# Attention stage of a vision tower in one kernel: row scores that wait per head, maxima turned and broadcast in one later step, last products by head

## The chip, the cores and the metric

One Trainium2 chip; the same program runs on its 8 cores, each with one image of the batch and its own copy of the weights. The metric is the device time in microseconds (us) of the slowest core, from launch to end.

## What is computed

One image (3 x 64 x 64) becomes 256 tokens of 192 features; then come one attention layer with 12 heads of 16 and one feed-forward layer whose weights and activations are rounded to 8 bits. Cut to what matters here:

```python
h = tok(x)                                   # 256 x 192 per image
q, k, v = split(layernorm(h) @ w_qkv.T + b)  # 12 heads of 16
p = softmax(q * 16**-0.5 @ k.T + 1.0)
h = h + (p @ v) @ w_out.T + b_out
u = gelu(layernorm(h) @ quant(W1).T + b1)    # quant: scale = max|W| / 127
u = clip(round(u / s_gelu), -128, 127) * s_gelu
y = u @ quant(W2).T + b2
h = h + clip(round(y / s_out), -128, 127) * s_out
```

## The kernel before

Tokens lie in two tiles of 128 rows. Each engine has its own program written out by hand, and they meet only at semaphores, so the order on an engine is the order of the code. TensorE's results go to 8 PSUM banks. `plan` gives each stage a bank and a use number; `claim` makes TensorE wait until the use before was freed, `take` makes a reader wait for the result, `free` gives the bank back, and `read` waits until a given use was freed.

The tokeniser and the first layer norm end near 25 us. `projections` (L439) makes the query and key features in four pieces n = 0 to 3: 0 and 1 queries, 2 and 3 keys, of heads 0 to 5 and 6 to 11. ScalarE adds the bias (L722, tile `HL`), VectorE writes the rounding rest (L910).

Attention is a pipeline over steps T = 0 to 8 with the six pairs of heads (L539 on TensorE, L726 on ScalarE, L956 on VectorE):
- `spread_heads(T)` (L463) spreads pair T; ScalarE copies queries `Q1` and, with one copy per head, keys `KK` (L729 to L733).
- `row_scores(T-1)` (L492), two matmuls per head; VectorE takes their row maxima (`row_max`, L945, tile `shift`).
- `shift_queries(T-2)` (L473) turns the maxima, VectorE adds them to the queries (L959, tile `QS`).
- `scores(T-2)` (L502); ScalarE takes the exponential (L748, L752, tile `prob`).
- `weigh(g, t)` (L520): products of probabilities and values for group g of four heads and key tile t, one matmul for each head, each into its own 32 partitions of PSUM, so into its own 32-column strip of the array. Heads 8 to 11 are group 2. The sums are copied to `osum`, turned by `turn(g)` (L530), normalised by VectorE (`normalise_heads`, L951 and L952), turned back (`heads_turned`, L577), copied by ScalarE to `oT` and projected (`project_out`, L582).

When what happens is set by a few constants:

```python
        WEIGH_AT = {4: 0, 6: 1, 8: 2}
        TURN_AT = {7: 0, 8: 1}
        MAX_AT = 3
```

The largest weights of the feed-forward layer, for its scales, go beside this: VectorE reduces slices (`largest`, L855) and columns (L922, `topmax`), TensorE turns the column maxima (L563, bank 7, at the end of step 3), VectorE reduces them (L927, L928), TensorE broadcasts them (L548, step 4), VectorE makes the scales (L931 to L935), and GpSimd rounds the weights (L326, L329) and then adds the output bias to the residual (L334, tile `hidb`). L590 and L594 put `hidb` into the two output banks. `project_out` adds the projection to them in two halves, c = 0 for heads 0 to 7 and c = 1 for heads 8 to 11.

After the second layer norm the up-projection gives six features tiles `gel` (L769, gelu on ScalarE). VectorE (L998) or, for tiles 1 and 3, GpSimd (L339) quantises them to `gel8`, VectorE casts them to `qg` (L1006), and TensorE adds the down-projection (L627). The order is written out in `QUANT_STEPS` (step 0 quantises, step 1 casts).

Of the kernel before, what the change touches and what calls it, by code (L numbers as in the profile page):

```python
# [28 lines left out]
P = 128  # L29
# [3 lines left out]
D = 3 * E  # L33
# [48 lines left out]
def vit_layer(nc, a, out):  # L82
    with ExitStack() as ctx:
# [111 lines left out]
        plan(7, "maxB")  # L195
        for s in range(PAIRS):
            plan(s % 2, "qk", s)
            plan(4, "qs", s)
            for j in range(2):
                plan(2 + j, "rows", s, j)  # L200
                plan(5 + j, "scores", s, j)
# [3 lines left out]
        LAG_ROWS, LAG_SCORES = 1, 2  # L205
        WEIGH_AT = {4: 0, 6: 1, 8: 2}
        TURN_AT = {7: 0, 8: 1}
        STEPS = PAIRS + 3
        MAX_AT = 3
# [34 lines left out]
        absmax, scales_ready = sem("absmax"), sem("scales_ready")  # L244
        top_ready, small_zero = sem("largest_by_row_ready"), sem("rows_of_largest_zero")
        w_rounded, quantised = sem("ffn_rounded"), sem("ffn_quantised")
        in8, in8_by_pool = sem("features_quantised"), sem("features_quantised_by_pool")
        in_bf16 = sem("quantised_features_ready")
# [23 lines left out]
        def _(pool):  # L272
# [50 lines left out]

            pool.wait_ge(scales_ready, 1)
# [5 lines left out]

            for t in range(TT):
                read(pool, "h", t)
            pool.wait_ge(loaded["owt"], 16)
            gp.tensor_tensor(hidb[:], hid[:], owt[:, O_BO:O_BO + D].unsqueeze(1).to_broadcast([P, TT, D]),  # L334
                             ALU.add).then_inc(hidb_ready, 1)
# [7 lines left out]
        def _(pe):  # L343
# [142 lines left out]
            def row_scores(s):  # L486

                read(pe, "qk", s)
                for j in range(2):
                    o = claim("rows", s, j)  # L490
# [33 lines left out]

            def turn(g):
# [13 lines left out]
            for T in range(STEPS):  # L539
# [4 lines left out]
                if T == MAX_AT + 1:  # L544
                    pe.wait_ge(consts, 2)
                    pe.wait_ge(small_zero, 1)
                    read(pe, "maxT")
                    filled(mm(claim("maxB")[:, 0:2], ones[:], small[:, 2:4], start=True, stop=True), "maxB")  # L548
# [12 lines left out]
                if T == MAX_AT:  # L561
                    pe.wait_ge(top_ready, 1)
                    filled(nc.tensor.transpose(claim("maxT")[0:2, 0:P], topmax[:], ident), "maxT")  # L563
                if T - 1 in WEIGH_AT and T != STEPS - 2:
                    weigh(WEIGH_AT[T - 1], 1)
                if T in WEIGH_AT:
                    weigh(WEIGH_AT[T], 0)
                    if T == STEPS - 1:
                        weigh(WEIGH_AT[T], 1)
                if T == STEPS - 1:  # L570
                    turn(1)
# [15 lines left out]

            outs = [claim("out", t)[:, 0:D] for t in range(TT)]
            pe.wait_ge(hidb_ready, 1)
            mm(outs[0], ident, hidb[:, 0, :], start=True, stop=False)  # L590
            turn(2)
            read(pe, "o", 1)
            heads_turned("oTA", 0, P)
            mm(outs[1], ident, hidb[:, 1, :], start=True, stop=False)  # L594
            read(pe, "o", 2)
            heads_turned("oTD", 1, E)
            read(pe, "oTA")
            project_out(0, P)
# [33 lines left out]
        def _(act):  # L632
# [89 lines left out]
            for n in (0, 2, 1, 3):  # L722
                nc.scalar.activation(HL[0:HALF, n, 0, :], take(act, "proj", n)[0:HALF, 0:N], ACT.Identity,
                                     bias=qkv[0:HALF, Q_B + n:Q_B + n + 1]).then_inc(f_hi, 1)

            for T in range(STEPS):  # L726
                if T < PAIRS:
                    i = take(act, "qk", T)
                    copy(Q1[:, T], i[:, 0:N])  # L729
                    for j in range(2):  # L730
                        r = slice(E * j, E * (j + 1))
                        last = copy(KK[r, T, j], i[r, N:2 * N])
                    free(last, "qk", T)  # L733
                if T - LAG_ROWS - 1 in range(TT):
# [32 lines left out]
            for f in range(FT):  # L767
                i = take(act, "up", f)
                free(nc.scalar.activation(gel[:, f, :], i[:, 0:N], ACT.Gelu, bias=owt[:, O_B1 + f:O_B1 + f + 1]),  # L769
                     "up", f)  # L770

# [5 lines left out]
        def _(dve):  # L777
# [132 lines left out]
            for m, n in enumerate((0, 2, 1, 3)):  # L910
                if m == 2:
                    largest(0, 1)
# [4 lines left out]

            largest(0, 2)
# [37 lines left out]
            for T in range(STEPS):  # L956
# [4 lines left out]
                if T == MAX_AT + 1:  # L961
                    free(v.tensor_copy(scal[:, MAX1:MAX2 + 1], take(dve, "maxB")[:, 0:2]), "maxB")
                if 0 <= T - LAG_ROWS < PAIRS:
                    row_max(T - LAG_ROWS)
                if T == 1:
                    largest(1, 2)
                if T == 2:
                    largest_of_columns()
                if T == MAX_AT:
                    largest_of_all()  # L970
                if T == MAX_AT + 1:
# [23 lines left out]
            for step, f in QUANT_STEPS:  # L995
# [5 lines left out]
                else:  # L1001
                    if f in POOL_F:
# [119 lines left out]
```

## Time and profile before

| | |
|---|---|
| median of 3 runs | 63.84 us (63.62 to 64.21) |
| the profiled execution | 64.24 us |
| its span on the slowest core, core 4 | 62.4 us |
| spans of the 8 cores | 60.1 to 62.4 us |
| busy of the span: TensorE, VectorE, ScalarE, GpSimd | 82%, 67%, 56%, 39% |

The profile is of one execution, on its slowest core. PE is TensorE (its matmuls; PEld its weight loads), DVE VectorE, ACT ScalarE, POOL GpSimd. The span runs from the first to the last instruction of a core; the time also holds what lies around it. A float32 matmul, as in `weigh`, the residual halves and `project_out`, leaves two records for one call. PEclk is the granted clock of TensorE, as a share of 2.4 GHz. Neighbouring instructions of an engine overlap a little, so starts are read against starts.

### The profile page before, as it was taken

The numbers are of one execution on the slowest core, as the hardware profiler recorded it, in microseconds if no ns is written. First come the engines' busy times: TensorE is split into PE (matmuls) and PEld (weight loads), VectorE is DVE, ScalarE is ACT, GpSimd is POOL, SyncE is SP. The second block draws the span as 40 slices with busy tenths as digits, with TensorE's granted clock in tenths as the row PEclk, the third lists the DMA queues.
The fourth block names the chain that finished last, engine by engine and source line by source line (L and its number), as shares of the span: only waits on it lengthen the run. The fifth ranks groups of instructions, "written<-read, shape, count | busy, mean of one in ns | idle before, by whom it ended". The sixth has DMA issues, their size and how long they took to land.

```text
span 62.4 us, 1247 instructions; the slowest of 8 cores (60.1 to 62.4 us)
## 1 busy us (share of the span) xinstructions
PE 51.5 (82%) x427; PEld 35.6 (57%) x429; DVE 41.8 (67%) x127; ACT 35.2 (56%) x90; POOL 24.4 (39%) x37
## 2 busy tenths in 40 slices
PE   0999903999999996995899999999999994998500
PEld 0333703979854534985788786675456833497200
DVE  3448049997690697997995977966607396559750
ACT  5222009762926296579488977856343889395010
POOL 6940008999999400000030302999900000039000
PEclk9999999999999999999999999999999999999999
DMA  0896989999940000000000000000000000000003
GB/s 0 273 218 110 171 262 313 307 334 310 333 181 6 0 0 10 0 0 10 0 0 0 0 0 0 0 0 0 10 0 0 0 0 0 0 0 0 0 11 115
DMA packets 1157, 4.64 MB, mean 74 GB/s; under 512 B 128, under 2 KB 384, under 8 KB 1024
## 3 DMA queue, kind: packets, MB, share of 16 engines
q1 hardware_dynamic: 1152, 4.58, 26.6%
q8 instruction: 3, 0.05, 0.3%
q14 instruction: 2, 0.02, 0.1%
HBM read 4.38 MB, written 0.20 MB: 73 GB/s over the span
## 4 chain that ended last, share of the span: by engine, by line
PE 59%; DMA 12%; DVE 12%; ACT 7%; issue 4%; SPq 1%; DVEq 1%
DMA low<-in_low 12%; PE ps L361 7%; PE ps L520 6%; PE ps L502 5%; PE ps L349 5%; PE ps L463 5%; PE ps L492 5%; DVE qg L1006 2%; PE ps L473 2%; ACT KK L633 2%; ACT gel L769 2%; PE ps L582 2%; DVE gel L998 2%; PE ps L395 2%; PE ps L421 2%
## 5 line engine op out<-in xcount | busy, mean ns | idle before, releaser
L349 PE MATMUL ps<-busy 128*128 128x512 bf16 x34 | 10.1, 442 | 1.6 <-DVE busy L786 1.5
L361 PE MATMUL ps<-xp,pick_row 128*128 128x96 bf16 x126 | 6.2, 206 | 2.5 <-DVE pick_row L796 2.5
L945 DVE TENSOR_REDUCE shift<-ps 128x2 fp32r<-128x512 f32 x12 | 7.7, 685 | 0.5 <-PE ps L492 0.5
L361 PEld LDWEIGHTS ps<-xp,pick_row 128*128 128x128 bf16 x126 | 5.6, 98 | 3.8 <-DVE pick_row L796 3.0
L748 ACT ACTIVATE prob<-ps 128x512 f32<-128x512 f32 x11 | 6.0, 596 | 3.0 <-PE ps L502 3.0
L810 DVE COPY_PREDICATED ps<-upper,ps 128x96 f32<-128x96 int32 (+4 forms) x24 | 6.7, 321 | 1.1 <-PE ps L361 0.8
L349 PEld LDWEIGHTS ps<-busy 128*128 128x128 bf16 x36 | 3.9, 111 | 5.8 <-issue 2.4
L321 POOL TENSOR_TENSOR V<-V,qkv 128x192 f32<-128x192 f32 x2 | 1.2, 596 | 13.5 <-ACT V L633 13.5
L339 POOL TENSOR_SCALAR gel<-gel,scal 128x256 int8<-128x256 f32 x2 | 2.1, 1050 | 10.4 <-ACT gel L769 10.4
L295 POOL TENSOR_SCALAR pick_row<-low,early 128x512 bf16<-128x512 uint8 x2 | 3.8, 1890 | 5.7 <-DVE low L793 5.7
L492 PE MATMUL ps<-KK,Q 128*128 128x256 f32 x24 | 4.2, 297 | 0.6 <-ACT KK L633 0.6
L633 ACT ACTIVATE KK<-ps 64x256 fp32r<-64x256 f32 x12 | 4.5, 372 | 0.1
L520 PE MATMUL ps<-prob,V 128*32 128x256 f32 x48 | 4.4, 390 | 0.0
L502 PE MATMUL ps<-QS,KK 128*128 128x256 f32 x24 | 4.3, 302 | 0.0
L959 DVE TENSOR_TENSOR QS<-ps,Q 128x256 fp32r<-128x256 f32 x6 | 2.5, 425 | 2.5 <-PE ps L473 2.4
L326 POOL TENSOR_SCALAR ffn<-ffn,scal 128x768 f32<-128x768 f32 (+1 forms) x3 | 3.0, 1015 | 3.0 <-DVE scal L932 3.0
L463 PE MATMUL ps<-HL,spread 96*128 96x256 f32 (+1 forms) x24 | 4.1, 298 | 0.0
L502 PEld LDWEIGHTS ps<-QS,KK 128*128 128x128 f32 x24 | 3.2, 189 | 1.2 <-DVE QS L959 1.2
L492 PEld LDWEIGHTS ps<-KK,Q 128*128 128x128 f32 x24 | 3.2, 190 | 0.9 <-ACT KK L633 0.9
L643 ACT ACTIVATE near<-low,early 128x512 bf16<-128x512 uint8 x2 | 1.3, 714 | 4.1 <-DVE low L793 4.1
L855 DVE TENSOR_REDUCE rawmax<-ffn 128x1 f32<-128x512 f32 (+1 forms) x6 | 3.6, 610 | 0.0
L463 PEld LDWEIGHTS ps<-HL,spread 96*128 96x128 f32 (+1 forms) x24 | 3.2, 189 | 0.5 <-issue 0.4
(168 smaller groups left out, 117.7 us busy)
## 6 DMA issues: line engine op xcount, KB each, us to landing
ffn<-in_ffn SPq DMA_DIRECT2D x1, 1344.0 KB, 16.0
tok<-in_tok SPq DMA_DIRECT2D x1, 928.5 KB, 10.5
qkv<-in_qkv SPq DMA_DIRECT2D x1, 674.0 KB, 12.3
low<-in_low SPq DMA_DIRECT2D x1, 512.0 KB, 7.5
early<-in_cst SPq DMA_DIRECT2D x1, 432.0 KB, 3.1
owt<-in_owt SPq DMA_DIRECT2D x1, 388.0 KB, 16.3
out<-yb SPq DMA_DIRECT2D x2, 96.0 KB, 1.7
```

The source lines that it names most:

```text
L295: gp.tensor_scalar(pick_row[:, first * P:end * P], low0[:, (first - FIRST0) * P:(end - FIRST0) * P], cst[:, C_ID_ROW:C_ID_ROW + 1], None, ...
L349: mm(ps[:, bank, :], busy[:, 0:P], busy[:], start=True, stop=True)
L361: last = mm(o[:, (n - first) * P:(n - first) * P + XW], pick_row[:, n * P:(n + 1) * P], xp[:, part, level * XW:(level + 1) * XW], start=(p ...
L463: last = mm(ok, spread[0:rows, k, part, i].rearrange("p h b d -> p (h b d)"), HL[0:rows, n, part, :], start=(part == 0), stop=(part == 1))
L492: last = mm(o[:, t * N:(t + 1) * N], Q1[:, s, t * P:(t + 1) * P], KK[:, s, j, :], start=True, stop=True)
L502: last = mm(o[:, t * N:(t + 1) * N], KK[:, s, j, t * P:(t + 1) * P], QS[:, s, :], start=True, stop=True)
L520: last = mm(ps[r, PV_BANK[g], 0:N], V[:, t, n, :], prob[:, n % 8, t, :], start=(t == 0), stop=(t == TT - 1))
L633: copy = lambda o, i: nc.scalar.activation(o, i, ACT.Copy)
L748: ins = nc.scalar.activation(prob[:, n % 8], i, ACT.Exp, scale=DH ** -0.5)
L810: v.copy_predicated(i[:, :, 0:w], upper[:, level, first:end].unsqueeze(2).to_broadcast([P, end - first, w]), i[:, :, w:2 * w]).then_inc(na ...
L855: v.tensor_reduce(rawmax[:, k, n:n + 1], weights[:, n * w:(n + 1) * w], axis=AX.X, op=ALU.max, apply_absolute_value=True).then_inc(absmax, 1)
L945: free(v.tensor_reduce(shift[:, s % 2, :, c], i.rearrange("p (t k) -> p t k", t=TT), axis=AX.X, op=ALU.max, negate=True), "rows", s, j)
```

## The change

1. `row_scores` waits for the first head's keys by a semaphore of its own (`first_keys`) and for the second head's only ahead of that head.
2. The bias additions of feature piece 3 move behind the first key copies on ScalarE and behind the first row maxima on VectorE; the last weight maximum moves one step later.
3. `MAX_AT` becomes 4. The maxima are turned after `shift_queries` of step 4 and broadcast at the end of the same step, in bank 4; VectorE reduces them behind the shifted queries and makes the scales behind the row maxima of that step.
4. The last products are no longer in step 8. `turn(1)` and the first residual half come first, then `weigh_last`, which goes by pairs of heads; the first projection half comes ahead of the last `heads_turned`.
5. GpSimd adds the bias to the residual ahead of the weight rounding.
6. ScalarE quantises the last `gel` tile, in place of VectorE.

```diff
@@ plan
-        plan(7, "maxB")
+        LAG_ROWS, LAG_SCORES, MAX_AT = 1, 2, 4
         for s in range(PAIRS):
             plan(s % 2, "qk", s)
             plan(4, "qs", s)
+            if s == MAX_AT - LAG_SCORES:
+                plan(4, "maxB")
...
-        WEIGH_AT = {4: 0, 6: 1, 8: 2}
+        WEIGH_AT = {4: 0, 6: 1}
@@ TensorE
             def row_scores(s):
-                read(pe, "qk", s)
                 for j in range(2):
+                    if j == 0:
+                        pe.wait_ge(first_keys, s + 1)
+                    else:
+                        read(pe, "qk", s)
                     o = claim("rows", s, j)
...
+            def weigh_last():
+                claim("pv", 2)
+                for pair in (((0, 0), (1, 0), (0, 1), (1, 1)), ((2, 0), (2, 1), (3, 0), (3, 1))):
+                    for j, t in pair:
+                        n = 8 + j
+                        if n == HEADS - 1 and t == 0:
+                            pe.wait_ge(last_head_begun, 1)
+                        else:
+                            read(pe, "scores", n // 2, n % 2)
+                        last = mm(ps[32 * j:32 * j + 32, PV_BANK[2], 0:N], V[:, t, n, :], prob[:, n % 8, t, :],
+                                  start=(t == 0), stop=(t == TT - 1))
+                filled(last, "pv", 2)
...
-                if T == MAX_AT + 1:
-                    pe.wait_ge(consts, 2)
-                    pe.wait_ge(small_zero, 1)
-                    read(pe, "maxT")
-                    filled(mm(claim("maxB")[:, 0:2], ones[:], small[:, 2:4], start=True, stop=True), "maxB")
+                if T == MAX_AT:
+                    pe.wait_ge(top_ready, 1)
+                    filled(nc.tensor.transpose(claim("maxT")[0:2, 0:P], topmax[:], ident), "maxT")
...
                 if T == MAX_AT:
-                    pe.wait_ge(top_ready, 1)
-                    filled(nc.tensor.transpose(claim("maxT")[0:2, 0:P], topmax[:], ident), "maxT")
+                    pe.wait_ge(consts, 2)
+                    pe.wait_ge(small_zero, 1)
+                    read(pe, "maxT")
+                    filled(mm(claim("maxB")[:, 0:2], ones[:], small[:, 2:4], start=True, stop=True), "maxB")
...
                 if T in WEIGH_AT:
                     weigh(WEIGH_AT[T], 0)
-                    if T == STEPS - 1:
-                        weigh(WEIGH_AT[T], 1)
-                if T == STEPS - 1:
-                    turn(1)
...
+            turn(1)
             outs = [claim("out", t)[:, 0:D] for t in range(TT)]
             pe.wait_ge(hidb_ready, 1)
             mm(outs[0], ident, hidb[:, 0, :], start=True, stop=False)
-            turn(2)
+            weigh_last()
             read(pe, "o", 1)
             heads_turned("oTA", 0, P)
             mm(outs[1], ident, hidb[:, 1, :], start=True, stop=False)
+            turn(2)
+            read(pe, "oTA")
+            project_out(0, P)
             read(pe, "o", 2)
             heads_turned("oTD", 1, E)
-            read(pe, "oTA")
-            project_out(0, P)
@@ ScalarE
-            for n in (0, 2, 1, 3):
+            for n in (0, 2, 1):
+                features_hi(n)
...
                         last = copy(KK[r, T, j], i[r, N:2 * N])
+                        if j == 0:
+                            last.then_inc(first_keys, 1)
                     free(last, "qk", T)
+                if T == 0:
+                    features_hi(3)
...
+            read(act, "up", FT - 1)
+            nc.scalar.activation(gel8[:, FT - 1, :], gel[:, FT - 1, :], ACT.Copy,
+                                 scale=scal[:, I_GELU:I_GELU + 1]).then_inc(in8_by_scalar, 1)
@@ VectorE
-                if T == MAX_AT + 1:
-                    free(v.tensor_copy(scal[:, MAX1:MAX2 + 1], take(dve, "maxB")[:, 0:2]), "maxB")
+                if T == MAX_AT:
+                    largest_of_all()
                 if 0 <= T - LAG_ROWS < PAIRS:
                     row_max(T - LAG_ROWS)
                 if T == 1:
+                    features_lo(3, 3)
+                if T == 2:
                     largest(1, 2)
-                if T == 2:
                     largest_of_columns()
                 if T == MAX_AT:
-                    largest_of_all()
-                if T == MAX_AT + 1:
+                    free(v.tensor_copy(scal[:, MAX1:MAX2 + 1], take(dve, "maxB")[:, 0:2]), "maxB")
                     read(dve, "maxB")
                     scales()
...
-QUANT_STEPS = ((0, 0), (1, 0), (0, 2), (1, 2), (1, 1), (0, 4), (1, 4), (1, 3), (0, 5), (1, 5))
+QUANT_STEPS = ((0, 0), (1, 0), (0, 2), (1, 2), (1, 1), (0, 4), (1, 4), (1, 3), (1, 5))
```

The order of instructions at two places, before and in the change; line numbers are those of each kernel. First VectorE around the third and fourth shifted queries (`QS`), before:

```order
L945 TENSOR_REDUCE shift<-ps 128x2 x2
L927 TENSOR_REDUCE small<-ps 2x1
L928 TENSOR_SCALAR small<-tok,small 2x2
L959 TENSOR_TENSOR QS<-ps,Q 128x256
L962 COPY scal<-ps 128x2
L945 TENSOR_REDUCE shift<-ps 128x2 x2
L931 TENSOR_SCALAR scal<-scal 128x2
L932 RECIPROCAL scal<-scal 128x2
L934 COPY scal<-owt 128x2
L935 RECIPROCAL scal<-scal 128x2
L959 TENSOR_TENSOR QS<-ps,Q 128x256
```

and in the change:

```order
L975 TENSOR_REDUCE shift<-ps 128x2 x2
L989 TENSOR_TENSOR QS<-ps,Q 128x256
L957 TENSOR_REDUCE small<-ps 2x1
L958 TENSOR_SCALAR small<-tok,small 2x2
L975 TENSOR_REDUCE shift<-ps 128x2 x2
L1001 COPY scal<-ps 128x2
L961 TENSOR_SCALAR scal<-scal 128x2
L962 RECIPROCAL scal<-scal 128x2
L964 COPY scal<-owt 128x2
L965 RECIPROCAL scal<-scal 128x2
L989 TENSOR_TENSOR QS<-ps,Q 128x256
```

The two reductions of the turned maxima (`small`) now follow the shifted queries and precede the row maxima (`shift`) of the same step; the copy and the scales (`scal`) follow those maxima without a break. Then TensorE from the last scores to the output projection, before (the x8 of `prob,V` are the last products, `tok,osum` the turns of groups 1 and 2, `hidb,tok` the residual halves, `tok,oN` the heads turned back):

```order
L502 MATMUL ps<-QS,KK 128x256 x4
L520 MATMUL ps<-prob,V 32x256 x8
L530 MATMUL ps<-tok,osum 128x128 x2
L590 MATMUL ps<-hidb,tok 128x192
L530 MATMUL ps<-tok,osum 128x128 x2
L577 MATMUL ps<-tok,oN 128x128 x2
L594 MATMUL ps<-hidb,tok 128x192
L577 MATMUL ps<-tok,oN 64x128 x2
L582 MATMUL ps<-owt,oT 128x192 x4
```

and in the change:

```order
L507 MATMUL ps<-QS,KK 128x256 x4
L549 MATMUL ps<-tok,osum 128x128 x2
L606 MATMUL ps<-hidb,tok 128x192
L540 MATMUL ps<-prob,V 32x256 x8
L592 MATMUL ps<-tok,oN 128x128 x2
L610 MATMUL ps<-hidb,tok 128x192
L549 MATMUL ps<-tok,osum 128x128 x2
L597 MATMUL ps<-owt,oT 128x192 x2
L592 MATMUL ps<-tok,oN 64x128 x2
L597 MATMUL ps<-owt,oT 128x192 x2
```

The turn of group 1 and the first residual half stand ahead of the last products, and the first half of the projection stands between the turn of group 2 and the last heads turned back.

## Rows read from the trace of the kernel before

**Rows 1.** The page: its first line and the chain that ended last, by engine.

```profile
span 62.4 us, 1247 instructions; the slowest of 8 cores (60.1 to 62.4 us)
...
PE 59%; DMA 12%; DVE 12%; ACT 7%; issue 4%; SPq 1%; DVEq 1%
```

**Rows 2.** The chain in order of time (start us, us, what).

```profile
28.39 0.39 ACT KK L633
...
28.82 0.74 PE ps L492 x4
...
34.62 0.34 ACT V L633
...
35.10 0.27 PE ps L563
```

**Rows 3.** Timeline of VectorE, 34 to 41.5 us (start us, us, ... [idle before <-releaser]).

```profile
34.08 1.28 DVE L945 TENSOR_REDUCE shift<-ps 128x2 fp32r<-128x512 f32 x2
35.41 0.28 DVE L927 TENSOR_REDUCE small<-ps 2x1 f32<-2x128 f32 x1
35.72 0.22 DVE L928 TENSOR_SCALAR small<-tok,small 2x2 f32<-2x2 f32 x1
...
36.93 1.29 DVE L945 TENSOR_REDUCE shift<-ps 128x2 fp32r<-128x512 f32 x2 [0.19 <-PE ps L492]
...
38.59 0.17 DVE L935 RECIPROCAL scal<-scal 128x2 f32<-128x2 f32 x1
39.06 0.42 DVE L959 TENSOR_TENSOR QS<-ps,Q 128x256 fp32r<-128x256 f32 x1 [0.30 <-PE ps L473]
39.40 1.28 DVE L945 TENSOR_REDUCE shift<-ps 128x2 fp32r<-128x512 f32 x2
41.25 0.42 DVE L959 TENSOR_TENSOR QS<-ps,Q 128x256 fp32r<-128x256 f32 x1 [0.57 <-PE ps L473]
```

**Rows 4.** Timeline of TensorE, 40 to 50 us.

```profile
40.78 0.43 PE L473 MATMUL ps<-id_r,shift 128*128 128x128 f32 x2
...
44.82 1.85 PE L520 MATMUL ps<-prob,V 128*32 128x256 f32 x16
46.59 0.44 PE L530 MATMUL ps<-tok,osum 128*128 128x128 f32 x2
...
47.20 0.44 PE L530 MATMUL ps<-tok,osum 128*128 128x128 f32 x2
...
48.57 1.57 PE L582 MATMUL ps<-owt,oT 128*128 128x192 f32 x8
```

**Rows 5.** Timeline of VectorE, 49 to 59 us.

```profile
49.85 0.69 DVE L861 BATCH_NORM_STATS2 stats<-ps 128x6 f32<-128x192 f32 x2 [0.97 <-PE ps L582]
...
57.49 0.61 DVE L1006 CAST qg<-gel 128x256 bf16<-128x256 int8 x2
...
58.40 0.29 DVE L1006 CAST qg<-gel 128x256 bf16<-128x256 int8 x1
```

**Rows 6.** Timeline of ScalarE, 46 to 57 us.

```profile
46.76 0.38 ACT L633 ACTIVATE osum<-ps 128x256 f32<-128x256 f32 x1 [0.92 <-PE ps L520]
...
48.71 0.38 ACT L633 ACTIVATE oT<-ps 64x256 f32<-64x256 f32 x1 [0.19 <-PE ps L577]
...
54.72 2.30 ACT L769 ACTIVATE gel<-ps,owt 128x256 f32<-128x256 f32 x6 [1.13 <-PE ps L616]
```

**Rows 7.** Timeline of TensorE in windows under 0.1 us, at 37.6, 38.0, 46.5.

```profile
37.53 0.42 PE L520 MATMUL ps<-prob,V 128*32 128x256 f32 x4
...
37.77 0.40 PE L520 MATMUL ps<-prob,V 128*32 128x256 f32 x4
...
46.28 0.38 PE L520 MATMUL ps<-prob,V 128*32 128x256 f32 x1
```

**Rows 8.** The page's costliest groups: GpSimd's quantisation of features.

```profile
L339 POOL TENSOR_SCALAR gel<-gel,scal 128x256 int8<-128x256 f32 x2 | 2.1, 1050 | 10.4 <-ACT gel L769 10.4
```

**Rows 9.** Core 0, 55.0 to 60.7 us: busy PE, PEld, DVE, ACT, POOL; then PEclk.

```profile
55.00:60.70 5.70, 1.76 (x15) 0.93 (x13) 3.09 (x10) 0.74 (x2) 1.05 (x2) 0.82 0.10 35
```

More of the change, by code:

```diff
@@ L204, in vit_layer @@
             plan(PV_BANK[g], "pv", g)
-        LAG_ROWS, LAG_SCORES = 1, 2
-        WEIGH_AT = {4: 0, 6: 1, 8: 2}
+        WEIGH_AT = {4: 0, 6: 1}
         TURN_AT = {7: 0, 8: 1}
         STEPS = PAIRS + 3
-        MAX_AT = 3
         plan(7, "o", 0)
@@ L244, in vit_layer @@
         absmax, scales_ready = sem("absmax"), sem("scales_ready")
+        first_keys = sem("first_heads_keys_ready")
         top_ready, small_zero = sem("largest_by_row_ready"), sem("rows_of_largest_zero")
@@ L247, in vit_layer @@
         in8, in8_by_pool = sem("features_quantised"), sem("features_quantised_by_pool")
+        in8_by_scalar = sem("last_features_quantised_by_scalar")
         in_bf16 = sem("quantised_features_ready")
@@ L322, in _ @@
                     "p (h d) -> p h d", h=HEADS), ALU.add).then_inc(values_ready, 1)
+            for t in range(TT):
+                read(pool, "h", t)
+            pool.wait_ge(loaded["owt"], 16)
+            gp.tensor_tensor(hidb[:], hid[:], owt[:, O_BO:O_BO + D].unsqueeze(1).to_broadcast([P, TT, D]),
+                             ALU.add).then_inc(hidb_ready, 1)
             pool.wait_ge(scales_ready, 1)
@@ L329, in _ @@
                 gp.tensor_scalar(w, u, -MAGIC, 1.0, ALU.add, ALU.mult).then_inc(quantised, 1)
[L331 to L335, printed above, removed]
             for f in POOL_F:
@@ L719, in _, with features_hi @@
             hi_parts("x", XA, XD, x_hi)
-            for n in (0, 2, 1, 3):
+            def features_hi(n):
                 nc.scalar.activation(HL[0:HALF, n, 0, :], take(act, "proj", n)[0:HALF, 0:N], ACT.Identity,
                                      bias=qkv[0:HALF, Q_B + n:Q_B + n + 1]).then_inc(f_hi, 1)
+            for n in (0, 2, 1):
+                features_hi(n)
             for T in range(STEPS):
@@ L907, in _, with features_lo @@
             largest(1, 1)
-            for m, n in enumerate((0, 2, 1, 3)):
-                if m == 2:
-                    largest(0, 1)
+            def features_lo(m, n):
                 i = take(dve, "proj", n)[0:HALF, 0:N]
@@ L916, in _ @@
                                             HL[0:HALF, n, 0, :].bitcast(F32), ALU.add, ALU.subtract), "proj", n)
+            features_lo(0, 0)
+            features_lo(1, 2)
+            largest(0, 1)
+            features_lo(2, 1)
             largest(0, 2)
@@ L1001, in _ @@
                 else:
-                    if f in POOL_F:
+                    if f == FT - 1:
+                        dve.wait_ge(in8_by_scalar, 1)
+                    elif f in POOL_F:
                         dve.wait_ge(in8_by_pool, POOL_F.index(f) + 1)
```

## The prediction

> **What bounds the kernel now.** I read the page first: all eight cores do the same work, the slowest has a span of 62.4 us, and the chain that ended last is TensorE for 59% and VectorE for 12% [rows 1]. Its DMA share lies ahead of the stages that change. The profiled execution took 64.24 us, so 1.84 us lie outside the span; it was 0.40 us slower than the median of 63.84 us. I work on its clock and take the difference over to the median.
>
> Then the chain in order of time, the timelines of VectorE, TensorE and ScalarE from 34 to 59 us, and narrow windows on TensorE. Four places matter. The chain shows the row scores of the first pair starting at 28.82, just after ScalarE's second key copy (28.39 for 0.39), and the transpose of the column maxima at 35.10, just after the copy of the values (34.62 for 0.34), which frees its bank [rows 2]. From 39 us on VectorE and TensorE pass the ball: row maxima, turn, shifted queries [rows 3, 4]. The last products of probabilities and values are 16 records from 44.82, and everything up to the output projection hangs behind them [rows 4]. The end goes from one VectorE instruction to the next [rows 5].
>
> **Part 1: row scores wait per head.** The first head's keys are ready when its copy ends, at 28.39, and no longer when the second head's does, at 28.78. So the first row scores start 0.39 earlier, at 28.43 for 28.82 [rows 2]. The second head's still start at 28.82; but VectorE needs 0.64 for one row maximum (1.28 for two [rows 3]), so it finds the second bank full. The fourth bias addition leaves its place ahead of the first query copy and comes behind the first key copies; its counterpart on VectorE comes behind the first row maxima, in place of a weight maximum. Their reader is the query spread of the fourth pair, some four microseconds later, so the cost is nil; without that cover it would be one copy, 0.39. Gain 0.39 (bounds: nothing, if the next stage waits the longer, and 0.39).
>
> **Part 2: maxima turned and broadcast in one step.** Two things go: TensorE's wait for the values' copy, and two small VectorE instructions ahead of the third shifted queries. Everything before is 0.39 earlier, so the third row maxima end at 34.08 + 1.28 - 0.39 = 34.97 [rows 3]. A turn starts 0.10 after the maxima (39.40 + 1.28 = 40.68, TensorE 40.78) and the queries follow 0.47 later (41.25) [rows 3, 4]. Now: turn 35.07, queries 35.54 to 35.96. On VectorE the reduction of the turned maxima now stands behind these, ahead of the fourth row maxima: 35.41 to 35.94 before, 0.53 [rows 3]. As neighbours on VectorE overlap by some 0.07 (queries at 39.06 for 0.42, maxima at 39.40), the fourth row maxima start near 36.42 and end at 37.71. Before: 36.93 + 1.29 = 38.22. The copy and the four scale instructions now follow in one piece. The last ended at 38.59 + 0.17 = 38.76, 0.54 behind the maxima; the copy adds one such 0.17. Less the overlap, VectorE is free for the fourth queries at 37.71 + 0.54 + 0.17 - 0.07 = 38.35, for 39.06 before [rows 3]: 0.71 earlier in all, of which 0.32 are part 2's. TensorE has fewer waits there and arrives at about the same time. From there the round trip repeats unchanged (39.06 to 41.25 is 2.19), as does the rest of the stage. Bounds of part 2: nothing, if TensorE's order decides again, and 0.53, if the reductions fell into idle time altogether. I take 0.32.
>
> The bias added to the residual moves ahead of the weight rounding on GpSimd. That engine's rounded weights are ready long before the up-projection; nil.
>
> **Part 3: the tail.** Before, TensorE waited in the last products for the exponentials, then turned group 1 and added the first residual half (46.59 to 47.20, 0.61 with a short wait), then turned group 2 as soon as ScalarE had copied it (46.76 + 0.38 = 47.14) [rows 4, 6]. Now turn and residual come first, under the exponentials, and the products start at 44.82 - 0.71 + 0.61 = 44.72. All exponentials are there soon after.
>
> What the eight products then cost is the open question. Each writes one 32-column strip and leaves two records. In a group of four on four strips all four first records start together at 37.53, and the four second ones from 37.77: strips run beside each other, and a strip needs some 0.23 per record [rows 7]. So if strips are independent queues, the eight products need two rounds: the last record starts at 44.72 + 0.69 = 45.41, its result is there 0.38 later, at 45.79, and the next full-width matmul starts 0.31 behind it (46.28, 46.59) [rows 4, 7], at 45.72. ScalarE copies the group 0.10 behind the result (46.66, 46.76), 45.89 to 46.27. Behind the products stand the first heads' transposes and the second residual half, like pieces, 0.61 again, so the turn of group 2 starts at 46.33 for 47.20: 0.87 earlier.
>
> Before, the first projection half stood behind the last transposes: four calls from 48.57 to 50.14, so two took some 0.65 and the second half could not begin before 49.22, although its operand was copied at 48.71 + 0.38 = 49.09 [rows 4, 6]. Now the first half is done while VectorE normalises group 2, and the second half follows the copy: 49.09 - 0.87 + 0.04 = 48.26 for 49.22, less 0.96. So the statistics start near 48.89 for 49.85 [rows 5]; ScalarE's table, which loads behind that copy, moves by 0.87 and still comes in time. Of the 0.96, 0.25 are part 3's. Bounds of part 3: a gain of 0.35 (the wait in 0.61 taken out), and a loss of 0.67 by the first rival.
>
> **Part 4: the last quantisation goes to ScalarE.** VectorE's last cast starts at 58.40, because a quantisation stands between it and the cast pair at 57.49 for 0.61 [rows 5]. Without it, it starts near 58.03, by the same overlap of 0.07: 0.37 less. ScalarE ends its six gelus at 54.72 + 2.30 = 57.02 [rows 6]. One more instruction costs it 0.38 by that row; at worst it is as slow as GpSimd's same work, 1.05 [rows 8], and ends at 58.07, which takes some 0.1 of the gain. Gain 0.37 (bounds 0.27 and 0.40).
>
> **Sum.** 0.39 + 0.32 + 0.25 + 0.37 = 1.33. The profiled execution's 64.24 becomes 62.91; the median's 63.84 becomes 62.51, say 62.5.
>
> **The rivals.**
> - Held-up strips, 63.4. The new order gives strips 0, 1, 0, 1, 2, 2, 3, 3, where before it was 0, 1, 2, 3, 0, 1, 2, 3. If a call to a strip that is at work holds back all calls behind it, the products start at 0, at 0.46 (second of strips 0 and 1, first of 2), at 0.92 (second of 2, first of 3) and at 1.38, and the last record at 1.61 for 0.69: 0.92 more. That gives 62.5 + 0.92 = 63.4. For it: before, two calls hardly ever meet on a busy strip, so no row excludes it. Against it: a second record that waits 0.23 for its own strip does not hold up the next strip's first [rows 7].
>  The Trainium skill (TensorE: Matmul & The Clock Gate, The mechanism) says that matmuls start and end strictly in program order, which would bring this case about; the rows fit that rule between calls but not between a call's second record and the next call's first.
> - Half held up, 62.95. If a call is only held back until its strip has begun the second record before it, strips 2 and 3 run about one pair of records late: 0.46 more.
> - The waits come back, 62.9. If the earlier start or the removed small instructions only lengthen a later wait, 0.3 to 0.4 of parts 1 and 2 is gone. For it: before, the fourth queries came 0.84 after their maxima (38.22, 39.06), the fifth only 0.57 (40.68, 41.25), so TensorE's own queue decided there [rows 3]. Against it: the changed order takes a transpose out of that queue.
> - Clock, slower, 65.9. In the last 5.7 us of core 0 the granted clock was 0.82 of 2.4 GHz, with TensorE at work for 1.76 of them [rows 9], so part of that stretch ran at 1.2. The change adds gaps on TensorE. If the clock fell ahead of the last products, these (1.85) and the projection (1.57) would take twice as long [rows 4]: 3.42 more, less 1.33, is 2.09 slower than now. It decides from the point where 1.3 us of chained matmuls run at the low level. Against it: TensorE is at work there for far more of the time than in that last stretch.
> - The change doing nothing would need the first head's wait to be met by the second copy; the new semaphore stands on the first copy, so I give it no chance of its own.
>
> **How the numbers follow.** Independent strips 0.50 (62.5), held up 0.27 (63.4), half held up 0.09 (62.95), waits back 0.08 (62.9), slower 0.06 (65.9, or a smaller loss of its kind). The range goes from 62.1, with every bound on the good side (0.39 + 0.53 + 0.35 + 0.40 = 1.67, so 62.17), to 63.6, the held-up case and 0.2 for the spread of medians; it leaves out the clock case and some tails. The likeliest case alone is 62.2 to 62.8. A measurement tells about 1% from no change, that is below 63.2 or above 64.5. Faster by over 1%: 0.49 of the first case, 0.05 of the second, 0.15 of the next two: 0.69. Within 1%: 0.26. Slower: 0.05.
>
> **What would show it.** Right: the first row scores at the end of the first key copy; the fourth queries on VectorE 0.7 earlier, counted from the first query copy; eight products whose last record starts 0.7 behind the first; the second projection half waiting for ScalarE; three casts in a row at the end. Held-up strips would show as first records of strips 2 and 3 more than 0.4 behind those of 0 and 1. The forecast is wrong if the fourth queries are less than 0.5 earlier, if the last cast waits for ScalarE, or if the granted clock falls before the up-projection.

## The result, and the profile after

The changed kernel takes 63.03 us (median of 4 runs, 62.84 to 63.33), beside 63.88 us (63.62 to 64.21) for the kernel before on the same chip: a ratio of 0.9855 [0.9815, 0.9895], 0.85 us at the medians. Run again later (e12, below) the two gave 62.97 and 64.02. Every time here is of fast runs alone: now and then an execution of any of these kernels, the one before too, falls into a slower state, of 65.5 to 70.8 us here. The forecast was 62.5 us, in a range of 62.1 to 63.6.

The page's first line and its chain by engine, for [rows 1]:

```profile
span 61.4 us, 1255 instructions; the slowest of 8 cores (59.2 to 61.4 us)
...
PE 63%; DMA 12%; DVE 11%; ACT 4%; issue 4%; SPq 1%; DVEq 1%
```

ScalarE's share of the chain fell from 7% to 4%. The chain in order of time, for [rows 2]:

```profile
28.06 0.27 ACT KK L650
...
28.37 0.91 PE ps L497 x4
...
37.53 0.68 PE ps L465 x4
38.21 0.17 PE ps L475 x2
```

The row scores of the first pair now start while the second key copy is still running. ScalarE's copies of the fourth pair and of the values (33.56 to 34.96 before), and the wait of the maxima's transpose behind them, are gone from the chain. The last two lines stand just ahead of the fourth shifted queries: TensorE's query spread and the turn behind it. They were on the chain before too, at 38.17 and 38.85, so TensorE's queue was already the later one there.

VectorE, for [rows 3] and, behind the dots, [rows 5]:

```profile
33.66 1.28 DVE L975 TENSOR_REDUCE shift<-ps 128x2 fp32r<-128x512 f32 x2
35.49 0.42 DVE L989 TENSOR_TENSOR QS<-ps,Q 128x256 fp32r<-128x256 f32 x1 [0.55 <-PE ps L475]
35.84 0.27 DVE L957 TENSOR_REDUCE small<-ps 2x1 f32<-2x128 f32 x1
36.14 0.22 DVE L958 TENSOR_SCALAR small<-tok,small 2x2 f32<-2x2 f32 x1
36.28 1.27 DVE L975 TENSOR_REDUCE shift<-ps 128x2 fp32r<-128x512 f32 x2
...
38.11 0.17 DVE L965 RECIPROCAL scal<-scal 128x2 f32<-128x2 f32 x1
38.42 0.42 DVE L989 TENSOR_TENSOR QS<-ps,Q 128x256 fp32r<-128x256 f32 x1
...
49.13 0.69 DVE L889 BATCH_NORM_STATS2 stats<-ps 128x6 f32<-128x192 f32 x2 [0.88 <-PE ps L597]
...
56.76 0.81 DVE L1038 CAST qg<-gel 128x256 bf16<-128x256 int8 x3
```

The reductions of the maxima stand behind the third shifted queries (35.49), as the order said; at the end three casts run in a row. VectorE is done with the scales at 38.28, yet the fourth queries start at 38.42.

TensorE, for [rows 4]:

```profile
37.46 0.75 PE L465 MATMUL ps<-HL,spread 96*128 96x256 f32 x4
38.04 0.34 PE L475 MATMUL ps<-id_r,shift 128*128 128x128 f32 x2
...
44.13 0.44 PE L549 MATMUL ps<-tok,osum 128*128 128x128 f32 x2
44.40 0.49 PE L606 MATMUL ps<-hidb,tok 128*128 128x192 f32 x2
44.82 1.20 PE L540 MATMUL ps<-prob,V 128*32 128x256 f32 x16
45.95 0.44 PE L592 MATMUL ps<-tok,oN 128*128 128x128 f32 x2
...
46.56 0.44 PE L549 MATMUL ps<-tok,osum 128*128 128x128 f32 x2
46.87 0.92 PE L597 MATMUL ps<-owt,oT 128*128 128x192 f32 x4
...
48.50 0.92 PE L597 MATMUL ps<-owt,oT 128*128 128x192 f32 x4 [0.47 <-ACT oT L650]
```

The eight products go in 1.13 us to the next full-width matmul (44.82 to 45.95), and the second projection half waits for ScalarE's copy. The new `gel` quantisation on ScalarE (timeline of ScalarE, for [rows 6]):

```profile
53.99 2.30 ACT L793 ACTIVATE gel<-ps,owt 128x256 f32<-128x256 f32 x6 [1.12 <-PE ps L633]
56.33 0.51 ACT L797 ACTIVATE gel<-gel,scal 128x256 int8<-128x256 f32 x1
```

It ends at 56.84 and takes 0.51, for 0.38 assumed.

**Where the gain arises.** I count moments from the start of the first query copy (27.73 before, 27.68 after), since everything ahead of it is unchanged. So counted they repeat within 0.02 us between the two runs of the changed kernel, ten times finer than the times of whole runs.

| Moment, us from the first query copy | before | after | gain | forecast |
|---|---|---|---|---|
| first row scores | 1.09 | 0.69 | 0.40 | 0.39 |
| third shifted queries | 8.43 | 7.81 | 0.62 | 0.62 |
| fourth shifted queries | 11.33 | 10.74 | 0.59 | 0.71 |
| turn of group 2 | 19.47 | 18.88 | 0.59 | 0.87 |
| statistics of the residual | 22.12 | 21.45 | 0.67 | 0.96 |
| first output scaling (`y`) | 31.32 | 30.25 | 1.07 | 1.33 |

The chain gained 1.07; the medians show 0.85 and 1.05 in the two measurements. Of the forecast's 1.33, 0.26 did not come, and all of it was missing by the statistics.

### The profile page after: what moved, and what is told of

It is laid out like the page before. It is cut to its first block, busy times and chain, and to the rows that moved or that the text cites. A ratio compares the mean times of both kernels' runs of the same rounds, so it can differ in the third digit from the quotient of the medians.

```text
span 61.4 us, 1255 instructions; the slowest of 8 cores (59.2 to 61.4 us)
## 1 busy us (share of the span) xinstructions
PE 51.6 (84%) x429; PEld 35.8 (58%) x429; DVE 41.3 (67%) x126; ACT 35.5 (58%) x91; POOL 24.4 (40%) x37
## 4 chain that ended last, share of the span: by engine, by line
PE 63%; DMA 12%; DVE 11%; ACT 4%; issue 4%; SPq 1%; DVEq 1%
DMA low<-in_low 12%; PE ps L363 7%; PE ps L507 7%; PE ps L497 6%; PE ps L351 5%; PE ps L465 5%; PE ps L525 4%; PE ps L475 3%; PE ps L597 2%; ACT gel L793 2%; PE ps L540 2%; DVE qg L1038 2%; PE ps L397 2%; PE ps L423 2%; DVE gel L1028 1%
## 5 line engine op out<-in xcount | busy, mean ns | idle before, releaser
L351 PE MATMUL ps<-busy 128*128 128x512 bf16 x36 | 11.0, 454 | 1.5 <-DVE busy L814 1.5
L889 DVE BATCH_NORM_STATS2 stats<-ps 128x6 f32<-128x192 f32 x4 | 1.4, 366 | 2.9 <-PE ps L423 2.0
```

Of the source, the lines that this page charges most:

```text
L351: mm(ps[:, bank, :], busy[:, 0:P], busy[:], start=True, stop=True)
```

## The experiments

Each kernel is the changed one with one edit. All moments below count from the first query copy, as in the table; "end" is the first output scaling, 30.25 in the changed kernel.

### The two waits that the forecast was sure of

**e1_wait_both**: the wait for the first head's keys is undone.

```diff
                     if j == 0:
-                        pe.wait_ge(first_keys, s + 1)
-                    else:
                         read(pe, "qk", s)
```

> The changed kernel, but the first head's row scores wait for both key copies again (all else kept). Theory (the wait is worth 0.39): first row scores 1.08 us behind the first query copy in place of 0.69, the fourth shifted queries of VectorE 0.39 later, the time 0.39 us above the changed kernel, ratio to the kernel before near 0.992. Rival (the wait only comes back at TensorE's queue in the next steps): row scores later, but the fourth shifted queries less than 0.15 later, ratio 0.986.

63.36 us (before in the same measurement: 64.04), ratio 0.9893 [0.9842, 0.9943]. The row scores start at 1.10, 0.41 late, and the later moments of the table are 0.36 to 0.38 late, the end at 30.61. Part 1 is worth 0.36 to 0.41, and nearly all of it reaches the end.

**e7_quantise_back**: the last quantisation on VectorE again.

```diff
-            nc.scalar.activation(gel8[:, FT - 1, :], gel[:, FT - 1, :], ACT.Copy,
-                                 scale=scal[:, I_GELU:I_GELU + 1]).then_inc(in8_by_scalar, 1)
...
-QUANT_STEPS = (..., (1, 4), (1, 3), (1, 5))
+QUANT_STEPS = (..., (1, 4), (1, 3), (0, 5), (1, 5))
```

> The changed kernel with the last feature tile quantised by VectorE again. Theory (the cast's place on VectorE decides): first output scaling, at 30.25 from the first query copy in the changed kernel, 0.37 to 0.40 later. Rival (GpSimd's second quantisation decides the end of the casts): within 0.1.

One execution, 63.68 us. Everything up to the gelus is unchanged (21.44 at the statistics); the end comes at 30.62, 0.37 later. Its VectorE rows:

```profile
57.39 0.34 DVE L1024 TENSOR_SCALAR gel<-gel,scal 128x256 int8<-128x256 f32 x1
...
58.41 0.42 DVE L1034 TENSOR_SCALAR y<-ps,scal 128x192 int8<-128x192 f32 x1 [0.35 <-PE ps L644]
```

### The strips, where the main rival stood

**e2_strip_runs** and **e3_strip_round**: the eight last products in two other orders of strips, 0,0,1,1,2,2,3,3 and 0,1,2,3,0,1,2,3.

```diff
-                for pair in (((0, 0), (1, 0), (0, 1), (1, 1)), ((2, 0), (2, 1), (3, 0), (3, 1))):
+                for pair in (((0, 0), (0, 1), (1, 0), (1, 1)), ((2, 0), (2, 1), (3, 0), (3, 1))):
+                for pair in (((0, 0), (1, 0), (2, 0), (3, 0)), ((0, 1), (1, 1), (2, 1), (3, 1))):
```

(The first line with a plus is e2, the second e3.)

> The changed kernel with the last products in strips 0, 0, 1, 1, 2, 2, 3, 3 in place of 0, 1, 0, 1, 2, 2, 3, 3. Theory (each strip is a queue of its own that takes at least two calls): the 16 records still take 1.2 us. Rival (a call to a busy strip holds back all behind it): first records of strips 1, 2 and 3 start 0.46 us after one another, 16 records take over 2.0 us, and the time rises by 0.8.

> The changed kernel with the last products in strips 0, 1, 2, 3, 0, 1, 2, 3. The changed kernel took 1.13 us from their start to the next full-width matmul where 1.00 was forecast. Theory (the 0.13 are lost because the strips' second calls come behind each other's weight loads, by the order): 1.00 to 1.05 here. Rival (the 0.13 are part of any eight calls, or a wait for the last exponential): 1.13 again.

One execution each, 63.33 and 63.11 us. Neither order moves anything (ends 30.25 and 30.26). TensorE in e2, the last line from a narrow window at 45.0:

```profile
44.94 1.20 PE L540 MATMUL ps<-prob,V 128*32 128x256 f32 x16
46.08 0.44 PE L592 MATMUL ps<-tok,oN 128*128 128x128 f32 x2
...
44.94 0.43 PE L540 MATMUL ps<-prob,V 128*32 128x256 f32 x3
```

It is 1.14 to the next full-width matmul, in e3 too. In e2 the second call already meets a busy strip, and six more stand behind it; it costs nothing. Three first records start together at 44.94, though in the order second calls to busy strips stand between them. The held-up rivals fall, and the 0.13 over the forecast's 1.00 is not the order's either. The Trainium skill (TensorE: Matmul & The Clock Gate, The mechanism) has matmuls start and end strictly in program order. By it e2 would have been the slowest order; here the measurement decides, and calls to different strips passed each other.

### GpSimd's residual sum, costed at nothing

**e4_residual_late**: GpSimd adds the bias to the residual behind the weight rounding again.

```diff
-            gp.tensor_tensor(hidb[:], hid[:], ..., ALU.add).then_inc(hidb_ready, 1)
...
+            gp.tensor_tensor(hidb[:], hid[:], ..., ALU.add).then_inc(hidb_ready, 1)
```

> The changed kernel, but GpSimd adds the bias to the residual behind the weight rounding again. The forecast took this move for nil. Theory now: the changed TensorE order wants the sum at 44.4 us, and GpSimd, which ends its rounding at 43.8, would have it at 44.8; so TensorE waits 0.4 us ahead of the first residual half and the time is 0.4 above the changed kernel, ratio near 0.992. Rival (nil as forecast): the exponentials or the copies hide it, ratio 0.986.

63.58 us, ratio to before 0.9934 [0.9893, 0.9974]; the end at 30.79, 0.54 late. GpSimd, then TensorE (two timelines):

```profile
43.82 1.00 POOL L336 TENSOR_TENSOR hidb<-hid,owt 128x384 f32<-128x384 f32 x1
```

```profile
44.96 0.56 PE L606 MATMUL ps<-hidb,tok 128*128 128x192 f32 x2 [0.37 <-POOL hidb L336]
45.45 1.09 PE L540 MATMUL ps<-prob,V 128*32 128x256 f32 x16
46.48 0.44 PE L592 MATMUL ps<-tok,oN 128*128 128x128 f32 x2
```

The residual half now stands ahead of the last products in TensorE's queue, and its operand is only ready at 44.82. Without the move part 3 would have been a loss of 0.46 (its 0.08, from e6 below, less 0.54): the forecast's "nil" looked at the weights that were delayed, and not at who now needs the sum earlier.

The same rows explain the 0.13. Started 0.62 later, counted from the first query copy, with all exponentials there, the sixteen records take 1.09 and the next matmul follows 1.03 behind their start, near the forecast's 1.00. In the changed kernel ScalarE and the products meet (windows of 0.1 us or less; first ScalarE at 44.5, then TensorE at 44.80 and at 44.93):

```profile
44.54 0.38 ACT L776 ACTIVATE prob<-ps 128x256 f32<-128x256 f32 x1
```

```profile
44.82 0.43 PE L540 MATMUL ps<-prob,V 128*32 128x256 f32 x3
...
44.82 0.56 PE L540 MATMUL ps<-prob,V 128*32 128x256 f32 x4
```

Three strips start at 44.82; the fourth's first record ends 0.13 behind theirs, because the first exponential of head 11 is ready at 44.92 and not before.

### The maxima

**e5_maxima_back**: turn, broadcast, reductions and scales of the maxima back in their old places (`MAX_AT` 3, bank 7).

```diff
+        plan(7, "maxB")
-        LAG_ROWS, LAG_SCORES, MAX_AT = 1, 2, 4
+        LAG_ROWS, LAG_SCORES, MAX_AT = 1, 2, 3
...
-                if T == MAX_AT:
-                    largest_of_all()
+                if T == MAX_AT + 1:
+                    free(v.tensor_copy(scal[:, MAX1:MAX2 + 1], take(dve, "maxB")[:, 0:2]), "maxB")
```

> The changed kernel with the old turn and broadcast of the maxima (steps 3 and 4, old places on VectorE), the rest kept. All times count from the first query copy, where the changed kernel has the third shifted queries at 7.81, the fourth at 10.74. Forecast's theory: the fourth come 0.32 later, at 11.06. Theory now (TensorE's own queue took a part of the gain): third 0.25 later, fourth 0.20 later, near 10.95, and the last output scaling 0.2 later. Rival (the move is worth nothing): both within 0.05.

One execution, 63.92 us: the fourth shifted queries at 11.65, 0.91 late and far outside both expectations. VectorE and, in the second fence, GpSimd:

```profile
35.23 0.88 DVE L957 TENSOR_SCALAR small<-tok,small 2x2 f32<-2x2 f32 x1
36.04 0.41 DVE L988 TENSOR_TENSOR QS<-ps,Q 128x256 fp32r<-128x256 f32 x1
```

```profile
35.10 1.00 POOL L328 TENSOR_TENSOR hidb<-hid,owt 128x384 f32<-128x384 f32 x1
```

A multiplication of two by two numbers takes 0.88 for 0.22 [rows 3]. GpSimd's residual sum, which the change put there, ends at 36.10 and VectorE's instruction at 36.11. That was a theory from one coincidence, so two kernels tested it.

**e10_maxima_and_residual_back**: e5 and e4 together, so that GpSimd is idle there.

> The old maxima of the fifth run, and GpSimd's residual sum behind the weight rounding as before. There the fourth shifted queries came at 11.65, 0.91 late, with VectorE's two-number multiplication of the maxima at 0.88 us in place of 0.22 beside GpSimd's residual sum. Theory (the two engines collide): the multiplication takes 0.22 again, the fourth queries come near 10.95, 0.2 behind the changed kernel; the tail waits for the residual as in the fourth run. Rival (the old order itself costs it): 0.88 and 11.6 again.

One execution, 64.30 us. VectorE:

```profile
35.88 0.22 DVE L957 TENSOR_SCALAR small<-tok,small 2x2 f32<-2x2 f32 x1
```

0.22 again, and the fourth queries at 10.99: 0.25 late, which is what part 2 is worth by itself at that place (e4, the changed kernel with GpSimd's sum moved back alone, has them at 10.75).

**e11_residual_in_halves**: e5 with GpSimd's sum as two instructions of half the width.

```diff
-            gp.tensor_tensor(hidb[:], hid[:], owt[:, O_BO:O_BO + D].unsqueeze(1)..., ALU.add)
+            for t in range(TT):
+                gp.tensor_tensor(hidb[:, t, :], hid[:, t, :], owt[:, O_BO:O_BO + D], ALU.add)
...
-            pe.wait_ge(hidb_ready, 1)
+            pe.wait_ge(hidb_ready, 2)
```

> The old maxima of the fifth run with GpSimd's residual sum in place, but as two instructions of half the size. Theory (VectorE's instruction waits until GpSimd's running instruction ends): the multiplication starts 0.13 into the first half and takes some 0.4 to 0.5 in place of 0.88. Rival (it waits until GpSimd is idle): 0.9 or more; rival (it runs at a lower rate all along): 0.88 again.

One execution, 63.54 us. VectorE, then GpSimd:

```profile
35.12 0.48 DVE L958 TENSOR_SCALAR small<-tok,small 2x2 f32<-2x2 f32 x1
```

```profile
34.99 1.15 POOL L329 TENSOR_TENSOR hidb<-hid,owt 128x192 f32<-128x192 f32 x2
```

0.48: VectorE waits for the GpSimd instruction that is running (in a narrow window the first half takes 0.60 and ends at 35.59, the multiplication at 35.60), not for GpSimd's work as a whole. The fourth queries come at 11.24.

### An attempt to win the missing part

**e8_turn_first**: TensorE turns the fourth pair's maxima ahead of the query spread of step 5, to take away what VectorE waits for at 38.28.

```diff
-                if T < PAIRS:
+                if T < PAIRS and T != 5:
                     spread_heads(T)
...
+                if T == 5:
+                    spread_heads(T)
```

> The changed kernel, but in step 5 TensorE turns the fourth pair's maxima ahead of the sixth pair's spread (in the changed kernel it does the spread first, 0.58 us, while the maxima are ready). Theory (TensorE's queue holds the fourth shifted queries, VectorE is free 0.2 earlier): fourth queries at 10.54 in place of 10.74 from the first query copy and everything behind 0.2 earlier, time 0.2 below the changed kernel. Rival (the scales on VectorE decide): 10.70 or later and the same time.

63.03 us, ratio 0.9852 [0.9805, 0.9899]: the same as the changed kernel. VectorE:

```profile
37.91 0.42 DVE L991 TENSOR_TENSOR QS<-ps,Q 128x256 fp32r<-128x256 f32 x1
38.69 1.29 DVE L977 TENSOR_REDUCE shift<-ps 128x2 fp32r<-128x512 f32 x2 [0.35 <-PE ps L497]
```

The fourth queries come 0.20 earlier (10.54), directly behind the scales: so the spread did hold them. But the next pair's row scores stand behind the spread, their maxima wait 0.35, and the fifth queries are 0.23 late (13.16), as is the end (30.48). The wait was only handed on.

### The tail

**e6_tail_back**: order of the tail as before (last products in step 8, then turns and residual, all of the projection last), the rest of the change kept.

```diff
-        WEIGH_AT = {4: 0, 6: 1}
+        WEIGH_AT = {4: 0, 6: 1, 8: 2}
...
+                    if T == STEPS - 1:
+                        weigh(WEIGH_AT[T], 1)
+                if T == STEPS - 1:
+                    turn(1)
...
-            turn(1)
...
-            weigh_last()
+            turn(2)
...
-            turn(2)
-            read(pe, "oTA")
-            project_out(0, P)
             read(pe, "o", 2)
             heads_turned("oTD", 1, E)
+            read(pe, "oTA")
+            project_out(0, P)
```

> The changed kernel with the old tail (last products by key tile right behind the last scores, then turn and first residual half; first projection half behind the last transposes), the rest kept. From the first query copy the changed kernel turns group 2 at 18.88 and starts the last statistics at 21.45. Forecast's theory: turn 0.16 later, statistics 0.25 later. Theory now: turn and residual only filled the wait for the exponentials, so the turn comes at the same time (within 0.03), and only the projection half counts, statistics 0.09 later.

One execution, 62.91 us. The turn of group 2 comes at 18.89, for 18.88 in the changed kernel, and the statistics at 21.53, 0.08 late. Its TensorE rows:

```profile
43.88 1.85 PE L525 MATMUL ps<-prob,V 128*32 128x256 f32 x16
45.66 0.44 PE L549 MATMUL ps<-tok,osum 128*128 128x128 f32 x2
...
46.27 0.44 PE L549 MATMUL ps<-tok,osum 128*128 128x128 f32 x2
...
47.63 1.57 PE L601 MATMUL ps<-owt,oT 128*128 128x192 f32 x8
```

The old products spend 1.78 us (43.88 to 45.66), 0.75 more than the 1.03 of e4, and this is waiting for exponentials; the change fills that wait with the turn and the residual half. But the products end at the same moment either way, because head 11's products start with the first of its two exponentials and then need their four records (table below). Only the projection half ahead of the last transposes gains: 0.08.

**e9_tail_new**: in step 7 the first residual half and the last scores come ahead of the second key tile's products of group 1. The last products follow these directly; the turn of group 1 and the second residual half come behind them, and the whole projection last.

```diff
                 if T == STEPS - 2:
                     turn(0)
-                    weigh(WEIGH_AT[T - 1], 1)
+                    outs = [claim("out", t)[:, 0:D] for t in range(TT)]
+                    pe.wait_ge(hidb_ready, 1)
+                    mm(outs[0], ident, hidb[:, 0, :], start=True, stop=False)
...
                     scores(s)
+                if T == STEPS - 2:
+                    weigh(WEIGH_AT[T - 1], 1)
...
+            weigh_last()
             turn(1)
...
-            mm(outs[0], ident, hidb[:, 0, :], start=True, stop=False)
-            weigh_last()
+            mm(outs[1], ident, hidb[:, 1, :], start=True, stop=False)
+            turn(2)
             read(pe, "o", 1)
             heads_turned("oTA", 0, P)
-            mm(outs[1], ident, hidb[:, 1, :], start=True, stop=False)
-            turn(2)
+            read(pe, "o", 2)
+            heads_turned("oTD", 1, E)
             read(pe, "oTA")
             project_out(0, P)
-            read(pe, "o", 2)
-            heads_turned("oTD", 1, E)
```

> The changed kernel with another tail: in step 7 the first residual half and the last scores come ahead of the second key tile's products of group 1, the last products follow these without a full-width matmul between, then come turn of group 1, second residual half, turn of group 2, both transposes, both projection halves. Theory (head 11's exponential, ready 0.15 after the last products begin, and TensorE's full queue set the tail): last exponentials 0.24 earlier, statistics at 21.2 in place of 21.45 from the first query copy, time 0.2 below the changed kernel. Rival (turning group 1 later puts VectorE's normalising and ScalarE's copies into the chain): statistics at 21.45 or later.

62.75 us, ratio 0.9797 [0.9753, 0.9841]. The turn of group 2 is 0.24 earlier than in the changed kernel (18.64), the statistics (21.29) and the end (30.09) 0.16. TensorE:

```profile
43.13 0.74 PE L507 MATMUL ps<-QS,KK 128*128 128x256 f32 x4
...
44.26 1.39 PE L540 MATMUL ps<-prob,V 128*32 128x256 f32 x16
45.58 0.44 PE L549 MATMUL ps<-tok,osum 128*128 128x128 f32 x2
...
46.18 0.44 PE L549 MATMUL ps<-tok,osum 128*128 128x128 f32 x2
...
47.55 1.57 PE L601 MATMUL ps<-owt,oT 128*128 128x192 f32 x8
```

The last scores start 0.24 earlier (15.59 for 15.83 from the first query copy), and with them head 11's exponentials and the turn. That the products themselves start 0.42 earlier (16.72 for 17.14) counts for nothing beyond that. As the projection stands behind the last transposes again, some is given back, 0.08 by e6. The tail in four kernels, from narrow windows on ScalarE and TensorE:

| Moment, us from the first query copy | before | after | e6 | e9 |
|---|---|---|---|---|
| first of head 11's two exponentials ends | 17.83 | 17.24 | 17.25 | 17.01 |
| last record of the last products starts | 18.55 | 17.96 | 17.97 | 17.73 |
| turn of group 2 | 19.47 | 18.88 | 18.89 | 18.64 |

The last record starts 0.72 behind the end of that exponential in all four kernels, with three orders of the tail, and the turn 0.91 or 0.92 behind that. The second exponential ends 0.27 behind the first (45.19 for 44.92 in the changed kernel), while the strip is still at its first two records; it holds nothing.

**e12_changed_again**: the changed kernel in the same measurement as e9.

> The changed kernel unaltered, on the chip and beside the runs of the kernel before that the ninth run has. Theory: ratio 0.985, fourth shifted queries at 10.74 and first output scaling at 30.25 from the first query copy. Rival (these moments vary from run to run by a tenth and carry no verdict): off by over 0.05.

62.97 us (62.67 to 63.02), ratio 0.983 [0.9797, 0.9863], end 30.24. By the moments e9 is 0.15 ahead; by the times, 62.75 and 62.97, the intervals of the ratios overlap, so the gain of e9 rests on the moments.

## Why the forecast was right, and where it missed

Sign and range were right; 1.33 was forecast and 1.07 came on the chain. Undone singly, the four parts are worth 0.36 (e1), 0.25 (e10), 0.08 (e6) and 0.37 (e7), 1.06 together. By the forecast's own steps:

- **Part 1, 0.39**: right. 0.40 at the row scores, 0.36 still at the end (e1). No cost of the moved bias additions shows: the third shifted queries gained just the 0.62 that the forecast's moments give (36.16 to 35.54).
- **Part 2, 0.32**: too large. At the fourth queries the whole gain was 0.59 for 0.71, so part 2 had 0.20 of the sum; put back alone it costs 0.25 (e10). The two small instructions did leave the path, and VectorE was free at 38.28, near the forecast 38.35. The step that failed is "TensorE has fewer waits there and arrives at about the same time": its turn stood behind the query spread (37.46, 38.04), which is the rival of the waits that come back, at a third of its price. e8 shows that it holds 0.20 at that place and that reordering only moves it on.
- **GpSimd's move, nil**: wrong by 0.54 (e4), and by luck the sum did not suffer: its tail starts the residual half without asking when its operand is ready, and the move that it priced at nothing is what had it ready. The forecast priced what the move delays. Its worth was on the other side: the tail's new order needs the sum 2.4 us earlier (residual half at 16.72 for 19.14). And the 2x2 multiplication must not run beside it: with the old maxima it would cost up to 0.66 (e5). In the change the sum (35.19 for 1.01) ends at 36.20, and the multiplication runs from 36.14 to 36.36, its usual 0.22; that the two moves go together is told by no line of the diff.
- **Part 3, 0.25**: 0.08 (e6). Turn and residual half took 0.69 for 0.61 (44.13 to 44.82), the products 1.13 for 1.00, and their last record started 0.82 behind the first for 0.7. "All exponentials are there soon after" was the failing step: head 11's first was there at 44.92, 0.10 behind the start of the products, and the end of the products hangs on it: their last record starts 0.72 behind it in the old order and the new. Work that is put ahead of the products can gain nothing beyond that. The strips were what the forecast said: 1.03 with the exponentials there (e4), and no order matters (e2, e3).
- **Part 4, 0.37**: right (e7, 0.37). ScalarE needs 0.51 for 0.38; it ends at 56.84, while VectorE is still at the three casts, so nothing waits.
- **Rivals**: held-up and half held-up strips are refuted: they put the last record 1.61 and 1.15 behind the first, and it came 0.82 behind, 0.10 of it the late exponential. The clock did not fall where that rival put it: 1.00 granted on every core of the profiled execution from 44 to 55 us, and 0.99 to 1.00 as the mean of each span. Only behind that did some cores show less, such as core 5 with 0.91 from 55.0 to 59.2.

What stays open is small: the chain says 1.07, the first measurement's medians 0.85, the second's 1.05; the stages ahead of the first query copy differ by that much between executions (the first query copy starts between 27.36 and 28.22 in the profiled ones), and no run here separates it further.

## What to carry to other kernels

When a piece of work moves ahead of a wait, ask what it was filling behind the wait: the tail's reorder looked like 0.25 and was 0.08, because the first exponential of the last head set the end in both orders. When an instruction is moved to another place on GpSimd, price both who waits for what it passes and who needs its own result earlier, and look at which SBUF-to-SBUF instructions of VectorE it will now run beside. And count moments from the last unchanged instruction: here that resolved 0.02 us, where the times of whole runs resolve 0.3.

## What the runs showed of the hardware

- A tiny VectorE instruction can be held for as long as GpSimd's current one runs. The 2x2 multiplication from SBUF to SBUF took 0.22 us with GpSimd idle (e10), 0.88 beside a sum of 128x384 with 1.00 (e5) and 0.48 beside the first of two halves (e11), and ended each time within 0.01 us of the GpSimd instruction. Instructions that read PSUM were not held: in the changed kernel the shifted queries (0.42) and the reduction (0.27) run beside the same sum (35.19 to 36.20) at their usual lengths. The Trainium skill (SBUF — State Buffer, Who interferes with whom) says that VectorE's `tensor_scalar` can take the port pair that it shares with GpSimd, and that whoever comes second is blocked for the whole instruction; e5, e10 and e11 agree, and show it for a VectorE instruction of only four numbers.
- Matmuls on different 32-column strips ran as four independent queues: eight calls, two to a strip, took 1.13 to 1.14 us to the next full-width matmul in three orders, 1.03 when no operand was late. That is four records to a strip: three times the 0.24 from start to start of [rows 7], and 0.31 from the last start to the next full-width matmul (46.28, 46.59; [rows 7, 4]).
